# Row maxima of a cross-attention softmax: 40 units of equal width in place of 44 of unequal width

## The diff under test

The keys of four heads are no longer split over units of 4, 3 and 2 heads that cross the borders of a group. For each batch and each four heads there are now five units: tile 0 with four heads of 128 keys (512 columns), tiles 1, 2 and 3 with the first three heads (462 columns each), and one unit with the fourth head of tiles 1, 2 and 3 side by side (three matmuls of 154 columns into one bank, one reduction). DVE's first copy of the keys covers four heads in place of six, POOL's the other twelve; PE's wait for POOL's copy moves ahead of the sixth unit. The units are dealt out over the steps anew.

```diff
-def groups_of_heads(qt):
-
-    if qt == 0:
-        return [(4 * n, 4, P) for n in range(4)]
-    return [(0, 3, C), (3, 3, C), (6, 3, C), (9, 3, C), (12, 2, C), (14, 2, C)]
+def units_of_maxima(b, i):
+
+    return [(b, (0,), 4 * i, 4, P), *((b, (qt,), 4 * i, 3, C) for qt in range(1, QT)),
+            (b, tuple(range(1, QT)), 4 * i + 3, 1, C)]
...
-        maxima_todo = [(b, qt, *h) for b in range(B) for i in range(4) for qt in range(QT)
-                       for h in groups_of_heads(qt) if h[0] // 4 == i]
-
-        shares = (7, 8, 6, 6, 6, 5, 5, 1)
+        maxima_todo = [u for b in range(B) for i in range(4) for u in units_of_maxima(b, i)]
+
+        shares = (7, 6, 5, 5, 6, 5, 5, 1)
         maxima_first = maxima_todo[:shares[0]]
-        FIRST_HEADS = 6
+        FIRST_HEADS = 4
...
-            cut = (0, 1, 2, 3, 4, 5, None) if g else (0, 1, 2, 4, 5, 6, None)
+            cut = (0, 1, 2, 3, 4, 5, None)
...
-                for b, qt, h0, nh, keys in todo:
+                for b, tiles, h0, nh, keys in todo:
                     ps = bank()
                     use_of["maxima", 4 * b + h0 // 4] = full[0]
-                    if h0 % 4 + nh > 4:
-                        use_of["maxima", 4 * b + h0 // 4 + 1] = full[0]
-                    o = ps[:, 0:nh * keys].rearrange("p (h k) -> p h k", h=nh)
-                    mm = pe.matmul(o, qT[:, 0, b, qt * P:qt * P + P], kTr[:, b, h0:h0 + nh, 0:keys],
-                                   start=True, stop=(qt >= 2), skip_group_check=True)
-                    if qt == 0:
-                        mm = pe.matmul(o, identb[:, :], mask_q[:, 0:nh, :], start=False, stop=True,
-                                       skip_group_check=True)
-                    if qt == 1:
-                        mm = pe.matmul(o[:, :, P:C], identb[:, :], mask_q[:, 0:nh, 0:C1], start=False,
-                                       stop=True, skip_group_check=True)
+                    for n, qt in enumerate(tiles):
+                        o = ps[:, n * nh * keys:(n + 1) * nh * keys].rearrange("p (h k) -> p h k", h=nh)
+                        mm = pe.matmul(o, qT[:, 0, b, qt * P:qt * P + P], kTr[:, b, h0:h0 + nh, 0:keys],
+                                       start=(n == 0), stop=(qt >= 2), skip_group_check=True)
+                        if qt == 0:
+                            mm = pe.matmul(o, identb[:, :], mask_q[:, 0:nh, :], start=False, stop=True,
+                                           skip_group_check=True)
+                        if qt == 1:
+                            mm = pe.matmul(o[:, :, P:C], identb[:, :], mask_q[:, 0:nh, 0:C1], start=False,
+                                           stop=True, skip_group_check=True)
                     mm.then_inc(turn_full, 1)
...
             turn_rows(1)
+            pe.wait_ge(kTr_ready, 1)
             maxima(maxima_first[5:6])
...
             for g in range(NG + 1):
-                if g == 0:
-                    pe.wait_ge(kTr_ready, 1)
                 if g == 2:
                     pe.wait_ge(kTr_ready, 2)
...
-                for b, qt, h0, nh, keys in todo:
+                for b, tiles, h0, nh, keys in todo:
                     ps = bank()
-                    dve.tensor_reduce(top[:, qt, h0:h0 + nh, 3 * HD],
-                                      ps[:, 0:nh * keys].rearrange("p (h k) -> p h k", h=nh),
+                    n = nh * len(tiles)
+                    to = top[:, tiles[0], h0:h0 + nh, 3 * HD] if nh > 1 else top[:, tiles[0]:tiles[-1] + 1, h0, 3 * HD]
+                    dve.tensor_reduce(to, ps[:, 0:n * keys].rearrange("p (h k) -> p h k", h=n),
                                       AX.X, ALU.max).then_inc(turn_free, 1)
```

## The computation

```
Q, K, V: 16 heads of 8 dimensions
scores = einsum('bhqd,bhkd->bhqk', Q, K) / sqrt(8)
scores = where(tril(ones(512, 154)), scores, -inf)
attn = softmax(scores, axis=-1)          # needs a row maximum for each head and query
x = x + tanh(g_xattn[0]) * (attn @ V).reshape(...) @ Wo.T
x = x + tanh(g_ffn[0]) * moe(layernorm(x))
```

## Where the time went without the edit

| | us |
|---|---|
| median of three runs | 137.53 |
| the profiled execution's own time | 137.86 |
| its span | 136.0 |
| PE busy | 121.4 (89%) |
| DVE busy | 103.6 (76%) |
| ACT busy | 74.3 (55%) |
| POOL busy | 80.8 (59%) |

### Profiler output for the unedited kernel

How to read it: one execution, slowest core, us unless ns; L and a number is a source line. 1 busy time by engine, 2 the same in 40 slices (tenths; PEclk the granted TensorE clock), 3 DMA queues, 4 the chain that set the end, 5 groups by cost and what they waited for, 6 DMA issues and landing times.

```text
span 136.0 us, 2256 instructions
## 1 busy us (share of the span) xinstructions
PE 121.4 (89%) x694; PEld 83.7 (62%) x694; DVE 103.6 (76%) x268; ACT 74.3 (55%) x135; POOL 80.8 (59%) x134
## 2 busy tenths in 40 slices
PE   5998989899989999999998989999799999988910
PEld 2443845355545647653447747898599999975610
DVE  5599947757575655469999998796499999986952
ACT  4923676183454073708743798672697778811300
POOL 6769869999998442104088887860077667762000
PEclk9999999999999999999999999999999999999995
DMA  3999987002250000000049911113821011038325
GB/s 98 258 217 225 221 230 230 0 5 70 87 154 0 5 0 0 0 0 2 0 148 281 303 52 40 60 40 80 176 80 38 14 37 53 32 44 282 81 110 154
DMA packets 20282, 13.27 MB, mean 98 GB/s; under 512 B 3388, under 2 KB 17997, under 8 KB 20272
## 3 DMA queue, kind: packets, MB, share of 16 engines
q1 hardware_dynamic: 17984, 10.11, 30.1%
q0 software_dynamic: 1024, 1.86, 3.9%
q10 hardware_dynamic: 1264, 1.18, 2.6%
HBM read 7.78 MB, written 5.58 MB: 98 GB/s over the span
## 4 chain that ended last, share of the span: by engine, by line
PE 42%; DVE 16%; POOL 13%; DMA 13%; issue 10%; POOLq 1%; SPq 1%; ACT 1%; DVEq 0%
PE av L984 6%; PE turn L928 6%; PE sc L1253 5%; DVE top L1379 5%; POOL slots L588 5%; PE av L992 4%; DMA last_results<-p,result_of 4%; PE turn L941 3%; PE sc L1269 3%; DMA late<-last_results 3%; DMA X<-x 2%; PE turn L947 2%; DMA parts_all<-slots 2%; DMA slots<-rows,slot_of 2%; POOL shared L515 2%
## 5 line engine op out<-in xcount | busy, mean ns | idle before, releaser
L1379 DVE TENSOR_REDUCE top<-turn 128x3 fp32r<-128x462 f32 (+2 forms) x44 | 26.2, 606 | 13.6 <-PE turn L928 7.4
L731 ACT ACTIVATE p_all<-sc 128x1024 f32<-128x1024 f32 x16 | 15.5, 1022 | 16.5 <-PE sc L960 16.5
L928 PE MATMUL turn<-shared,q_all 128*128 128x462 f32 (+2 forms) x44 | 20.4, 468 | 2.4 <-DVE top L1379 0.8
L588 POOL DMA_INDIRECT slots<-rows,slot_of x16 | 17.6, 1100 | 8.2 <-issue 7.6
L637 POOL DMA_INDIRECT results<-p,result_of x13 | 14.6, 1124 | 13.0 <-DVE p L1668 8.6
L1253 PE MATMUL sc<-q_all,w_all 128*128 128x320 f32 x96 | 17.9, 323 | 0.0
L805 ACT ACTIVATE late<-sc,B 128x320 f32<-128x320 f32 x32 | 14.9, 522 | 2.1 <-PE sc L1253 2.0
L928 PEld LDWEIGHTS turn<-shared,q_all 128*128 128x128 f32 x44 | 8.3, 189 | 10.8 <-ACT q_pack_all L694 3.8
L1253 PEld LDWEIGHTS sc<-q_all,w_all 128*128 128x128 f32 x96 | 14.2, 188 | 1.1 <-DVE q_all L1658 0.6
L1685 DVE TENSOR_TENSOR shared<-late,shared 128x640 fp32r<-128x640 f32 x16 | 13.1, 822 | 0.3
L579 POOL TENSOR_SCALAR_AFFINE_SELECT p_all<-p_all 128x512 f32<-128x512 f32 x7 | 4.5, 637 | 7.8 <-ACT p_all L731 7.8
(11 more groups left out here) (257 smaller groups left out, 284.2 us busy)
## 6 DMA issues: line engine op xcount, KB each, us to landing
W<-w SPq DMA_DIRECT2D x8, 256.0 KB, 3.6
p_all<-w SPq DMA_DIRECT2D x8, 256.0 KB, 5.3
slots<-slot SPq DMA_DIRECT2D x1, 1386.0 KB, 10.8
results<-zeros SPq DMA_DIRECT2D x2, 512.0 KB, 9.5
parts_all<-slots SPq DMA_DIRECT2D x5, 198.0 KB, 2.9
X<-x SPq DMA_DIRECT2D x2, 256.0 KB, 3.5
last_results<-zeros SPq DMA_DIRECT2D x1, 512.0 KB, 6.2
xn_all<-results SPq DMA_DIRECT2D x2, 256.0 KB, 4.9
```

The costliest lines, as they stand in the source:

```text
L588: nc.gpsimd.indirect_dma_start(out=slots, out_offset=bass.IndirectOffsetOnAxis(ap=slot_of[:, c:c + 1], axis=0), in_=rows[:, t, :], in_offs ...
L731: act.activation(p0[:, t, heads, :], sc[:, heads, :], ACT.Exp, scale=SCALE).then_inc(sc_free, 1)
L928: mm = pe.matmul(o, qT[:, 0, b, qt * P:qt * P + P], kTr[:, b, h0:h0 + nh, 0:keys], start=True, stop=(qt >= 2), skip_group_check=True)
L1379: dve.tensor_reduce(top[:, qt, h0:h0 + nh, 3 * HD], ps[:, 0:nh * keys].rearrange("p (h k) -> p h k", h=nh), AX.X, ALU.max).then_inc(turn_f ...
```

## Forecast, written ahead of the run

GpSimd was taken to set the start, TensorE and VectorE in turn the stretch to 29.7 us, TensorE the rest: 137.53 + 0.55 - 1.2 + 0.4 = 137.3 us, no change, range 136.3 to 138.6.

## On the chip

Faster: a run takes 0.88% less time than it did.

The kernel after the change takes 136.94 us (median of 22 runs), the kernel before 138.07 us (median of 22 beside them). The ratio is 0.9912, 95% interval 0.9892 to 0.9931: faster by 0.9%, about 1.2 us (1.0 to 1.5 us). The prediction said 137.3 us, no change.

The account below looks back on a forecast made before the run.

Parts of the forecast that it names:

- TensorE has work nearly all the time: From 19.5 to 64.0 us: TensorE almost always busy, so a cheaper row maximum on VectorE pays only where TensorE waits.
- Two units fewer in the first part: Up to 29.7 us: eight units become six, each worth about its 0.64 us reduction, some hidden; -1.2 us.
- GpSimd's larger key copy: At the start: GpSimd copies 308 more key columns, and the head of the queue waits for them; +0.55 us.
- The new shapes on TensorE: From 29.7 us: eight fourth-head units for twelve matmuls (+0.55 us), more masks, last unit; together +0.4 us.
- The last unit: Before the last packing, which waits for it: the unit grows from two heads to three; +0.16 us.
- The stated other side: Each 154-column matmul pays a whole 0.19 us weight load, +1.7 us, first stage gives nothing back: 139.8 to 140.3 us; no separate chance.

Follow-up runs that it names:

- second profile of after: A second profiled execution of the unchanged kernel after the change, used for its timeline rows; that execution took 136.6 us.
- first profile of after: The first profiled execution of the unchanged kernel after the change, which fell into a slow execution; it took 138.16 us.

## Review

### Why the prediction missed the gain

**What made the kernel faster: four units fewer stand between the first scores and those of group 3.** With four units put back in the new shapes that stretch took 19.59 us, against 16.66 and 16.91 us in two profiles of the kernel after, and the kernel took 139.72 us, more than the kernel before (ratio 1.0107, 1.0033 to 1.0182). A unit costs 0.67 to 0.73 us there, so the four gave back 2.7 to 2.9 us. The new shapes and their order took 1.9 us of that again (0.97 us before the scores of group 3, 0.88 us behind them), which leaves 0.8 to 1.1 us from the first maxima to the last group's scores; the runs show about 1.2 us (1.0 to 1.5 us). The small rest was not located.

- **TensorE has work nearly all the time, so cheaper reductions pay only where it waits.** As a hint where to look this held, as a bound it did not. Four reductions on VectorE alone cost 1.24 to 1.49 us of their 2.56 us, four matmuls on TensorE alone 0.74 to 0.99 us of their 1.25 us. A busy share of 93% (17.37 of 18.62 us in the kernel before) left room for 1.25 us of waits, and both engines were the limit in turn.
- **Two units fewer in the first part, -1.2 us.** This is the step that failed most. It counted only the first step of the loop (eight units to six) and passed over the next two, where six became five each: the diff's line of shares shows it. The price for a unit, about its reduction of 0.64 us with a part hidden, was nearly right and if anything low: 0.67 to 0.73 us, as much as the reduction or a little more. Four units at that price give -2.8 us.
- **GpSimd's larger key copy, +0.55 us at the head of the queue.** Its size was right (2.75 to 3.27 us), its effect was nil: with the old copies the kernel took 136.74 us against 136.58 us with the new ones, and the first scores came 8.04 us after the first maxima in both. GpSimd did set the first scores before the change. But the new units lay 0.52 us more on TensorE ahead of the first packing (it starts 5.87 us after the first maxima, not 5.35 us), and ScalarE's copy of the packed queries then ends last. The two delays stand side by side and do not add: 8.06 us before, 8.04 us after. Moreover GpSimd's chain grew by 0.2 us only: from the start of its selections for the packing to its ones it took 10.37 us before and 10.58 and 10.59 us in the two profiles of after. And the unit that TensorE does behind these ones shrank, from 0.66 us (tile 0 with its mask) to 0.41 us at most.
- **The new shapes on TensorE, +0.4 us.** The sign was right and the size far too small: 1.85 us, for the shapes and their order together. The unit itself was sized well: a fourth-head unit took 0.49 us with its mask and 0.45 us without it, where 0.40 to 0.45 us was forecast and the masks stood apart. The terms of the prediction add up to 0.8 us; about half was taken off for gaps, with no row for it. The rest is a matter of what is set against what. At an equal count of 44 the twelve two-head units turn into four of three heads and eight fourth-head ones, by the starts in the traces some 2.1 us more of TensorE's time; the prediction set the eight against the twelve alone, although the matmuls of the four (4 x 0.31 = 1.2 us) are part of the gain from fewer units once already. Twelve reductions grew from 0.478 to 0.641 us as well, 2.0 us of work on VectorE. The split of the matmuls is the part that was measured: with one matmul of 462 columns in place of three of 154 the kernel was 1.34 to 1.60 us shorter in the trace, 0.17 to 0.20 us for each unit. How the remaining 0.25 to 0.5 us divides between the engines and the order was not separated.
- **The last unit, +0.16 us.** Near the end of the second batch two reductions stand in VectorE's queue ahead of the last packing, and both grew from two heads to three, 0.478 to 0.641 us, 0.33 us of work. At the scores nothing of it arrived: from those of group 6 to those of group 7 it took 4.40 us before and 4.39 us after.
- **The stated other side, 139.8 to 140.3 us.** It priced the split matmuls at a whole weight load each, +1.7 us, close to the 1.85 us that the shapes really cost, but not for its reason: three of them took 0.45 us and not three loads of 0.19 us. It gave the first stage nothing back. The kernel with 44 units in the new shapes is nearly that case: 139.72 us. What kept the kernel from it is the four units.

On the same matmuls the Trainium skill, in "TensorE: Matmul & The Clock Gate", section "Back-to-back issue gap", says that the spacing of matmuls that each follow a weight load is set by both of them together, pipelined. The trace agrees: three matmuls of 154 columns and their mask, with three weight loads of about 0.19 us and one of 0.10 us, took 0.49 us, less than these loads one behind the other and more than the 0.31 us of one matmul of 462 columns with its single load.

So the errors ran against each other: the gain of the count was seen less than half, the cost of the shapes at a fifth, and a cost of GpSimd was booked that did not arrive. Their sum, -0.2 us, came within 1 us of the measured -1.2 us by cancelling, which is luck. The 137.3 us looks nearer to the measured 136.94 us than that, because it was counted from 137.53 us, the median of three runs, where 22 runs of the kernel before gave 138.07 us.

### What to carry to other kernels

Where two engines hand small units back and forth through two banks, price a unit by taking it out or putting it in whole: here it cost 0.67 to 0.73 us, more than either engine's share by itself (0.31 to 0.37 and 0.19 to 0.25 us) and than the two together. Count what moves in every step of the loop, not in the first one only, and keep the price of fewer units apart from the price of other shapes; here they were 2.8 us and 1.9 us with opposite signs, and the change won only by the difference. The splits still cost time: with one matmul for each of the eight fourth-head units the stretches were 1.3 to 1.6 us shorter in the trace. That matmul meets the queries of one tile only, so it is no way to compute these maxima; it says what a shape without the split could win.

### What the runs showed of the hardware that was not expected

A VectorE instruction of eight elements in a row took anything from 0.16 to 0.97 us, depending on what GpSimd did. It is the product of two SBUF tensors (std). In the second profile of after it came just ahead of GpSimd's subtraction:

```profile
31.04 0.16 DVE L1611 TENSOR_TENSOR std<-mean_var,rstd 128x8 f32<-128x8 f32 x1
...
31.22 1.29 POOL L569 TENSOR_TENSOR w_low<-W,w_low 128x512 fp32r<-128x512 f32 x1
```

With the key copies of before it came 0.3 us after that had begun:

```profile
30.83 1.28 POOL L569 TENSOR_TENSOR w_low<-W,w_low 128x512 fp32r<-128x512 f32 x1
31.15 0.97 DVE L1611 TENSOR_TENSOR std<-mean_var,rstd 128x8 f32<-128x8 f32 x1
```

It ended at 32.12 us, GpSimd's at 32.11 us. TensorE then waited 0.31 us for the reduction behind it, which is the scatter of 0.3 us in the stretch from the scores of group 0 to those of group 3:

```profile
32.99 0.50 PE L925 MATMUL turn<-shared,q_all 128*128 128x512 f32 x1 [0.31 <-DVE top L1377]
```

In the first profile of after the pair ended at 32.37 and 32.36 us, in the kernel with the added matmuls on TensorE alone at 32.36 and 32.35 us. The reductions, whose one input lies in PSUM, kept their 0.64 us beside the same subtractions. The Trainium skill, in "SBUF — State Buffer", section "SBUF: two separate sides", calls the port pair that VectorE and GpSimd share an exclusive lock which the loser waits for in full, for VectorE instructions with two SBUF inputs against GpSimd ones that read SBUF. The trace agrees, to 0.01 us.

The other direction showed too. GpSimd's three selections for the packing took 2.21 us beside VectorE's key copy of six heads (two SBUF inputs, 1.24 us) and 1.89 us beside that of four heads (0.92 us): VectorE's 0.32 us came off both, so that GpSimd's chain grew by less (0.2 us) than its own copy did (0.52 us).
